# Query blocks of 512 instead of 256 in the sliding-window attention of a two-layer transformer kernel

**Profiler page.** One profiled execution on the slowest core, in us unless ns is written; L12 is line 12 of the kernel. 1 busy time (PEld: TensorE's weight loads), 2 busy tenths in 40 slices (PEclk: granted clock), 3 DMA queues, 4 the chain that ended last, 5 costly groups with the idle time before them and its releaser, 6 DMA issues.

```text
span 5975.4 us, 50749 instructions; the slowest of 8 cores (5956.7 to 5975.4 us)
## 1 busy us (share of the span) xinstructions
PE 4036.0 (68%) x17749; PEld 1611.3 (27%) x18000; DVE 1833.0 (31%) x3087; ACT 1195.8 (20%) x1558; POOL 10.0 (0%) x23
## 2 busy tenths in 40 slices
PE   0000477777777746898989865666666489898987
PEld 0000222222222212333434322223222134343433
DVE  0001534444333253212121234545454421212121
ACT  0000144344444421000000112222221110101010
POOL 0000000000000000000000000000000000000000
PEclk9999788888888878999999977667667799998998
DMA  9998000000000002333333310000000133333334
GB/s 133 124 110 110 9 9 9 9 1 9 9 2 1 9 14 92 120 133 115 134 118 135 110 64 11 6 6 11 2 1 23 44 111 137 109 138 116 131 116 162
DMA packets 73075, 404.24 MB, mean 68 GB/s; under 512 B 8416, under 2 KB 9056, under 8 KB 44416
## 3 DMA queue, kind: packets, MB, share of 16 engines
q1 hardware_dynamic: 70480, 342.19, 16.5%
q0 software_dynamic: 2352, 58.79, 8.8%
HBM read 451.35 MB, written 67.11 MB: 87 GB/s over the span
## 4 chain that ended last, share of the span: by engine, by line
PE 59%; DVE 17%; another core or an unknown queue 9%; ACT 6%; issue 6%; DMA 2%; DVEq 0%; POOL 0%; ACTq 0%; SPq 0%; POOLq 0%
PE PPa L1097 9%; PE PPb L1104 8%; PE P L1145 7%; PE P L525 5%; ACT ebuf L730 4%; PE P L1134 4%; PE PPa L1061 3%; PE PPb L1068 3%; PE P L780 3%; PE P L630 2%; DVE nacc L581 2%; PE P L536 2%; PE P L812 2%; PE P L890 2%
## 5 line engine op out<-in xcount | busy, mean ns | idle before, releaser
L1097 PE MATMUL PPa<-xn,eg 128*128 128x512 bf16 x2040 | 580.0, 436 | 0.3 <-issue 0.2
L1104 PE MATMUL PPb<-xn,eg 128*128 128x512 bf16 x1972 | 514.8, 401 | 5.8 <-issue 1.9
L730 ACT ACTIVATE ebuf<-PPa,bias_sb 128x1024 bf16<-128x1024 f32 (+1 forms) x376 | 366.4, 975 | 651.2 <-PE PPa L715 651.0
L367 PE MATMUL PPa<-lnbf,ones_bf 128*128 128x512 bf16 x125 | 63.7, 510 | 639.7 <-ACT lnbf L357 624.2
L1111 DVE TENSOR_TENSOR t2b<-silu_t,PPb 128x512 bf16<-128x512 bf16 x256 | 176.0, 687 | 912.4 <-PE PPb L1104 908.4
L1145 PE MATMUL P<-hh,dw 128*128 128x512 bf16 x2004 | 449.5, 379 | 2.3
L730 ACT ACTIVATE ebuf<-PPb,bias_sb 128x1024 bf16<-128x1024 f32 (+1 forms) x376 | 366.2, 974 | 116.7 <-PE PPb L715 106.5
L1109 ACT ACTIVATE silu_t<-PPa 128x512 bf16<-128x512 f32 x256 | 152.8, 597 | 1132.9 <-PE PPa L1097 1108.7
L525 PE MATMUL P<-xn,w 128*128 128x512 bf16 x979 | 294.6, 452 | 116.9 <-DVE nacc L581 32.8
L780 PE MATMUL P<-ebuf,zv 128*66 128x512 bf16 x480 | 206.5, 430 | 145.4 <-DVE aout L853 73.4
L1104 PEld LDWEIGHTS PPb<-xn,eg 128*128 128x128 bf16 x2048 | 215.3, 105 | 293.5 <-issue 90.9
(11 more groups left out here) (152 smaller groups left out, 4229.6 us busy)
## 6 DMA issues: line engine op xcount, KB each, us to landing
eg<-expgu_bf SPq DMA_DIRECT2D x128, 1024.0 KB, 4.8
sgsu<-sgsu_bf SPq DMA_DIRECT2D x128, 512.0 KB, 3.3
dw<-dwcc_bf SPq DMA_DIRECT2D x64, 1024.0 KB, 7.0
sd<-sd_bf SPq DMA_DIRECT2D x64, 512.0 KB, 4.1
expgu_bf<-expgu POOLq DMA_DIRECT2D x4, 4096.0 KB, 422.9
x<-xin SPq DMA_DIRECT2D x8, 1024.0 KB, 132.6
sgsu_bf<-sgsu POOLq DMA_DIRECT2D x1, 8192.0 KB, 290.9
dwcc_bf<-dwcc POOLq DMA_DIRECT2D x1, 8192.0 KB, 554.2
```

The lines of the kernel that those rows point to most:

```text
L730: e.activation(dst, src, AF.Exp, bias=bias_ap[:, 0:1], scale=0.125),
L1097: e.matmul(P[pp][:], eg_sl[sl][:, (h2 * 8 + ccx) * 128:(h2 * 8 + ccx) * 128 + 128], sb["xn"][:, ccx * S + q0:ccx * S + q0 + QCA], start=(c ...
L1104: e.matmul(P[2 + pp][:], eg_sl[sl][:, 2048 + (h2 * 8 + ccx) * 128:2048 + (h2 * 8 + ccx) * 128 + 128], sb["xn"][:, ccx * S + q0:ccx * S + q ...
```

**Timings so far.**

| what | us |
|---|---|
| median of 2 runs | 6215.36 (5984.9 to 6445.82) |
| the profiled execution's own time | 5976.97 |
| its span, slowest core | 5975.4 |
| TensorE matmul busy | 4036.0 (68%) |
| VectorE busy | 1833.0 (31%) |
| ScalarE busy | 1195.8 (20%) |

**Computes.**

```python
x = x + attn_a(layernorm(x))   # causal, rotary positions, softmax over all keys
x = x + ffn(layernorm(x))      # shared expert and 16 routed experts
x = x + attn_b(layernorm(x))   # sliding window, below
x = x + ffn(layernorm(x))

# attn_b: 16 heads of 64, T = 2048 tokens, WINDOW = 256
attend = (j <= i) & (j >= i - WINDOW)
scores = jnp.einsum('bhqd,bhkd->bhqk', Q, K) * scale + mask
weights = jax.nn.softmax(scores, axis=-1)
out = jnp.einsum('bhqk,bhkd->bhqd', weights, V)
return out.transpose(0, 2, 1, 3).reshape(B, T, D_MODEL) @ Wo.T
```

**Change tried.** The query block of the second attention is 512, so there are four blocks for a pair of heads and not eight. A block now takes six key tiles (the first block four), and the mask has six column groups. The score tile of a step fills both PSUM banks, and the buffers that are sized by the block double.

```diff
@@ -19,8 +19,8 @@
 DH = 64
 QCA = 512
 NQA = 4
-QCB = 256
-NQB = 8
+QCB = 512
+NQB = 4
 NE = 16
 WINDOW = 256
 
@@ -195,8 +195,8 @@
         ma[:, r * QCA:(r + 1) * QCA] = (qq >= kk + 128 * r).astype(BF)
     d["maska"] = ma
     qq2 = np.arange(QCB)[None, :]
-    mb = np.zeros((128, 4 * QCB), BF)
-    for i, r in enumerate((-2, -1, 0, 1)):
+    mb = np.zeros((128, 6 * QCB), BF)
+    for i, r in enumerate((-2, -1, 0, 1, 2, 3)):
         off = qq2 - kk - 128 * r
         mb[:, i * QCB:(i + 1) * QCB] = ((off >= 0) & (off <= WINDOW)).astype(BF)
     d["maskb"] = mb
@@ -231,7 +231,7 @@
     din("csA", (128, S), BF16)
     din("csB", (128, S), BF16)
     din("maska", (128, 4 * QCA), BF16)
-    din("maskb", (128, 4 * QCB), BF16)
+    din("maskb", (128, 6 * QCB), BF16)
     din("identf", (128, 128))
     din("esel", (NE, NE * 128), BF16)
     din("selab", (128, 256), BF16)
@@ -402,7 +402,7 @@
         pre = {"a": a}
         pre["csA"] = ar("csA", (128, S), BF16) if a else None
         pre["csB"] = ar("csB", (128, S), BF16) if a else None
-        pre["mask"] = ar("maska", (128, 4 * QCA), BF16) if a else ar("maskb", (128, 4 * QCB), BF16)
+        pre["mask"] = ar("maska", (128, 4 * QCA), BF16) if a else ar("maskb", (128, 6 * QCB), BF16)
         pre["Qh"] = ar("Qh", (128, 2 * S), BF16)
         pre["Kh"] = ar("Kh", (128, 2 * S), BF16)
         pre["VT"] = ar("VT", (128, 2 * 16 * 130), BF16)
@@ -692,7 +692,7 @@
                     pv_lo, pv_hi = 0, 4 * qc + 4
                     str_lo = 4 * qc
                 else:
-                    kts = [t_ for t_ in range(2 * qc - 2, 2 * qc + 2) if t_ >= 0]
+                    kts = [t_ for t_ in range(4 * qc - 2, 4 * qc + 4) if t_ >= 0]
                     pv_lo, pv_hi = kts[0], kts[-1] + 1
                     str_lo = -10**9
                 nkt = len(kts)
@@ -734,7 +734,7 @@
                     pv_use, tmask = eb2, texp
                     if use_mask and pv_lo <= kt < pv_hi:
                         mb2 = embuf[:, sl4:sl4 + 2 * QC]
-                        r = (kt - 4 * qc) if a else (kt - 2 * qc + 2)
+                        r = (kt - 4 * qc) if a else (kt - 4 * qc + 2)
                         msl = mask[:, r * QC:r * QC + QC]
                         tmask = k.op("v", lambda e, mb2=mb2, eb2=eb2, msl=msl:
                                      e.tensor_tensor(
```

**Effect.** New time over old: 0.9825, so faster.

With blocks of 512 queries the kernel takes 0.9825 of the time before (95% interval 0.9779 to 0.9871), that is 1.3 to 2.2% less. The profiled executions took 5865.47 us after and 5976.97 us before, 111.50 us apart. The medians over all executions, 6049.59 and 5988.12 us, contain executions in which one die ran at a lower clock, so the ratio is taken from the undisturbed ones.

A forecast was written before the change was run, and what follows sets the result against it. The prediction took TensorE, the second attention's busiest engine, held up by low clock and divide waits, as the bound. Wider steps +55 us and divides -80 us gave -25 us from 5975, so 5950 us, range 5890 to 6040.

The forecast's parts named there:

- 55 us for wider steps: Second attention: 176 steps of 512 queries replace 240 of 256, adding 71 us TensorE time at low clock, taken as 55.
- 80 us saved at the divides: Second attention: background units spread over all four blocks partly fill every divide, leaving 4 us each, 128 us over 32.
- halving the divides by itself saves nothing: Second attention: 32 unfilled divides at 6.27 us cost 200 us, against 207.6 us for 64 before, no gain.
- The rival, slower at 6045 us: Second attention: background work doesn't shorten the longer divide, whole stage at low clock, all 71 us added; no separate chance given.

**Why the prediction was wrong.**

The prediction was 5950 us, range 5890 to 6040, as the difference of 55 us for wider steps and 80 us saved at the divides. The kernel came out at 5865 us in the profile, 0.9825 of before (0.9779 to 0.9871), below the range. The direction was right, the size was not.

**The main cause is that a pair of heads is broken by four divides and not by eight.** With the divide over 512 queries alone, every step still 256 wide and the background work used up as early as before, the kernel took 0.9798 of the time before (0.975 to 0.9846), all of the gain. In that run five pairs of heads took 491.5 us in place of 563.5. TensorE's idle time fell by 53 us, and 51 of these are waits at the divide: 98.8 us for 20 divides in place of 149.4 for 40. The other 19 us are running time, of the same steps, at a granted clock of 0.73 in place of 0.70.

**The step that failed is the claim that halving the divides by itself saves nothing.** The prediction set 32 divides at 6.27 us of waiting, 200 us, against 64 at 3.24, 207.6 us: no gain. It took the whole 80 us from background units that now reach every block. Measured in the profiled executions, half the divides alone gave 110 us (5976.97 to 5866.61), 102 of them within the second attention. The comparison behind the step was between unlike things: 3.24 us was a mean over blocks that mostly had background work, 6.27 us a block that had none. It also missed seven waits of the same kind, with which the mean before is 3.72 us. Like with like, over five pairs with background work, two small divides wait 7.47 us and a large one 4.94; without it, 2 x (2.38 + 1.23) = 7.22 us and 6.27. And it left out that TensorE's running time falls with the breaks.

**The even spread of the background work is worth far less than 80 us.** Dealt out evenly over the blocks of 256 alone, it changed nothing (1.0002, 0.998 to 1.0023). With blocks of 512 and wide steps, the units spread over all places took 17 us less in five pairs, and 27 us less in the whole of the profiled executions, than the units put early; the intervals of the ratios (0.9825 both) do not tell the two apart. That TensorE's idle time fell by 51.9 us over five pairs, by estimate some 73 over the seven pairs with background work, and so comes near the forecast 80, is luck: the reason given was not the one.

**The price of the wider steps was too high.** It was put at 55 us, from 1.22 us for a step of 256 and 2.07 for one of 512, both read at the low clock, and something taken off for full clock. With the background work early in both, wide steps took 495.0 us for five pairs and narrow ones 491.5, and 5892.78 against 5866.61 us in the profiled executions: 3.5 to 26 us more, not 55. Again the ratios, 0.9825 (0.9758 to 0.9892) and 0.9798, do not tell the two apart. In the five pairs the wide steps have 14.0 us more idle time (161.0 against 147.0) but 10.5 us less running time (333.9 against 344.5), at a clock of 0.81 against 0.73.

So the price held the clock fixed between two kernels, and it isn't. Between the kernels before and after, TensorE's running time over five pairs fell from 363.25 to 329.55 us and the granted clock rose from 0.70 to 0.84. What that is worth can be read on work that the change doesn't touch, the 512-column projections of the background (busy us, mean ns; idle before), before, with the divides halved alone, and after:

```profile
L525 PE MATMUL P<-xn,w 128*128 128x512 bf16 x310 | 103.2, 492 | 21.4 <-ACT Qh L550 11.4 <-DVE nacc L581 5.6 <-PE P L812 2.6
```
```profile
L527 PE MATMUL P<-xn,w 128*128 128x512 bf16 x320 | 94.3, 448 | 12.3 <-ACT Qh L552 6.3 <-DVE nacc L583 4.4
```
```profile
L525 PE MATMUL P<-xn,w 128*128 128x512 bf16 x320 | 77.7, 386 | 12.6 <-DVE nacc L581 6.3 <-ACT Qh L550 5.5
```

The same matmuls went from a mean of 492 ns to 448 and 386 ns, about 26 us over the five pairs between before and after, even with ten records missing before. In the changed kernel's blocks without background work the step takes 2.07 and 2.23 us at first and 1.30 us later, after matmuls that ran without a wait; before, all matmuls of such a block stay at 0.37 to 0.42 us for 256 columns, with the granted clock at 0.53, from one divide to the next. The Trainium skill, "TensorE: Matmul & The Clock Gate", Part 1, says that "the default state is throttled, and activity releases the throttle"; the shortening from 0.63 to 0.38 us within a block agrees with it. That the extra columns are in part paid back by the clock is read from these traces; no run changed the clock and nothing else.

**The rival, slower at 6045 us, did not come.** It needed the stage to stay at the low clock; the stage's clock rose.

**What stays open** is how much of the rise in clock is owed to fewer breaks and how much to wider matmuls (0.70 before, 0.73 with fewer divides alone, 0.81 to 0.84 with both), and why half as many breaks save so much more in a pair with background work. Without such work two blocks of 256 took 19.38 us and one of 512 with narrow steps 18.34, about 4 us in a pair; with it a pair went from 112.7 to 98.3 us. A run that filled TensorE during the divides raised the clock of the bare blocks from 0.53 to 0.69 and gained nothing, 0.9984 (0.9953 to 1.0015), but there the added matmuls delayed the divide itself.

The busy share would have told none of this. TensorE is at 68% before and 69% after. The Trainium skill, "Trainium Kernel Development and Optimization", Performance Expectations, calls matmul busy time "a bad metric for how close a kernel is to roofline, because matmuls are pipelined"; here it moved by one point while the time fell by 1.75%.

**What to carry to other kernels.**

Where an engine waits for a short serial chain once per block, count the chains before the columns: halving their number paid here even though the larger block wastes 47% more columns on masked scores, and the same gain came with the chains halved and no column added. Take the cost of a chain from blocks that are alike in all else, background work included: here the saving in bare blocks (4 us a pair) was far from that in blocks with background work (14 us a pair). Don't price added matmul work at the clock of the kernel before when the change also removes the pauses around it.

**What was not expected of the hardware.**

More columns took less time: five pairs with 47% more columns in the steps kept TensorE running for 329.55 us in place of 363.25, at a granted clock of 0.84 in place of 0.70. And pauses can be filled without the clock following: the blocks without background work, filled from 58% matmul-busy (61.65 of 107 us) to 77% (83.45 of 108 us), stayed at 0.53. Nor does background work put into every pause have to help: dealt out evenly over the blocks of 256, it cut TensorE's idle time over five pairs from 200.3 to 183.2 us, but the clock of the stretch fell from 0.70 to 0.67 and the time stayed; over the blocks of 512 the clock went from 0.81 to 0.84 and five pairs took 17 us less.
